# A vision block with a scan, attention and a quantised layer: the middle reordered, the first loads rearranged

### Which function is being tuned?

```python
# x (32, 3, 64, 64); 16 patches of 16x16 per image; D = 256, 16 heads of 16
h = patches(x) @ W.T + b + pos_emb                      # (32, 16, 256)

scores = (h @ Wg)[..., 0] + bg[0]
mask = top_k(scores, 4 of 16)
xn = layernorm(h, ln1_w, ln1_b)
q, kk, vv = xn @ Wq, xn @ Wk, xn @ Wv                   # one key and value head for 16 query heads
attn_out = softmax(q @ kk.T / 4) @ vv @ Wo
s = tanh(s @ A.T + xn[:, t] @ Wb); y[:, t] = s @ Wc + Dp * xn[:, t]      # scan over 16 tokens
x2 = h + (attn_out + y) * m + h * skip_gate * (1.0 - m)
block = x2 + gelu(layernorm(x2, ln2_w, ln2_b) @ W1 + b1) @ W2 + b2

h = layernorm(h + block)
hq = quantise_4_bits(h @ hadamard)
h = layernorm(h + hq @ ternary(weight).T)
```

### What does the change do?

The ln and b1 vectors are loaded as rows of one tile and turned into columns by one transpose. Positions and the patch bias move from ScalarE's DMA queue to SyncE's, behind the image chunks; the gate vectors move ahead of the key, value and query weights. The value blocks get a space of their own, shared with later operands, and no longer wait for the scores. `ternary_scales`, the scores, the shifts, the residual sums of the first two tiles, and the transposes and split of the ternary weights move to earlier places; mix_states(1) and (2) and three quarters of the high parts of W2 move to later ones. The gated rows go from GpSimd to ScalarE, the last low parts of W2 go behind the inverse root, and an activation with Gelu on one column is put ahead of the feed-forward part.

```diff
...
         blocks = sb("blocks", [P, HPC, B * T])
+        table = sb("table", [P, 1])
...
         had = sb("had", [P, C, D], F32R)
-        ln1w = sb("ln1w", [P, C])
-        ln1b = sb("ln1b", [P, C])
-        ln2w = sb("ln2w", [P, C])
-        ln2b = sb("ln2b", [P, C])
-        b1c = sb("b1c", [P, FJ])
+        param_rows = sb("param_rows", [4 * C + FJ, P])
+        params = sb("params", [P, 4 * C + FJ])
+        ln1w, ln1b, ln2w, ln2b = [params[:, i * C:(i + 1) * C] for i in range(4)]
+        b1c = params[:, 4 * C:]
         wg_row = sb("wg_row", [P, D])
...
         xn2, = carve(xn_space, (2, C, D))
-        xn_hi_space = sb("xn_hi_space", [P, C * R], F32R)
-        xn_lo_space = sb("xn_lo_space", [P, C * R], F32R)
-        (xn2_hi,), (xn2_lo,) = carve(xn_hi_space, (2, C, D)), carve(xn_lo_space, (2, C, D))
+        late_r = sb("late_r", [P, 4 * C * R], F32R)
+        xn2_hi, xn2_lo, h2T_hi, h2T_lo = carve(late_r, (2, C, D), (2, C, D), (NT, C, P), (NT, C, P))
+        v_blocks = late_r[:].bitcast(F32).rearrange("p (h n) -> p h n", h=HPC)
...
-        o_hi_space = sb("o_hi_space", [P, C * R], F32R)
-        o_lo_space = sb("o_lo_space", [P, C * R], F32R)
-        (h2T_hi,), (h2T_lo,) = carve(o_hi_space, (NT, C, P)), carve(o_lo_space, (NT, C, P))
         stats = sb("stats", [P, NT, 6])
...
         ld_w = [sem(f"ld_tok{c}") for c in range(CH)]
-        ld_ln, ld_wb, ld_wkv, ld_wq = sem("ld_ln"), sem("ld_wb"), sem("ld_wkv"), sem("ld_wq")
+        ld_param, params_T, params_ready = sem("ld_param"), sem("params_T"), sem("params_ready")
+        ld_wb, ld_wkv, ld_wq = sem("ld_wb"), sem("ld_wkv"), sem("ld_wq")
         ld_wc, ld_wo, ld_rows, ld_gates, ld_fw = sem("ld_wc"), sem("ld_wo"), sem("ld_rows"), sem("ld_gates"), sem("ld_fw")
...
                 sp.dma_start(x_in[:, c], x.rearrange("b c (i r) w -> c b i (r w)", i=NP)[c]).then_inc(ld_x[c], 16)
+            for i, src in enumerate((ln1_w, ln1_b, ln2_w, ln2_b)):
+                sp.dma_start(param_rows[i * C:(i + 1) * C], src.rearrange("(a p) -> a p", p=P)).then_inc(ld_param, 16)
+            sp.dma_start(param_rows[4 * C:], b1.rearrange("(a p) -> a p", p=P)).then_inc(ld_param, 16)
+            for k in range(TPT):
+                sp.dma_start(pos_rows[k * B:(k + 1) * B], tok_pos.rearrange("(t k) d -> k t d", k=TPT)[k]
+                             .partition_broadcast(B)).then_inc(ld_pos, 16)
+            sp.dma_start(tok_b_row[:], tok_b.partition_broadcast(P)).then_inc(ld_pos, 16)
             sp.dma_start(a_in[:], A.rearrange("(a p) n -> p a n", p=P)).then_inc(ld_a, 16)
             sp.dma_start(wb_in[:], Wb.rearrange("(a p) n -> p a n", p=P)).then_inc(ld_wb, 16)
-            for dst, src in ((ln1w, ln1_w), (ln1b, ln1_b), (ln2w, ln2_w), (ln2b, ln2_b)):
-                sp.dma_start(dst[:], src.rearrange("(a p) -> p a", p=P), allow_slow_non_contiguous=True).then_inc(ld_ln, 16)
+            sp.dma_start(bg_col[:], bg.partition_broadcast(P)).then_inc(ld_gates, 16)
+            sp.dma_start(sg_col[:], skip_gate.partition_broadcast(P)).then_inc(ld_gates, 16)
+            sp.dma_start(wg_row[:], Wg.rearrange("d a -> (d a)").partition_broadcast(P)).then_inc(ld_gates, 16)
             sp.dma_start(wk_in[:], Wk.rearrange("(a p) n -> p a n", p=P)).then_inc(ld_wkv, 16)
...
             sp.dma_start(cst[:, P:], consts[:, P:]).then_inc(ld_cst, 16)
-            sp.dma_start(bg_col[:], bg.partition_broadcast(P)).then_inc(ld_gates, 16)
-            sp.dma_start(sg_col[:], skip_gate.partition_broadcast(P)).then_inc(ld_gates, 16)
-            sp.dma_start(wg_row[:], Wg.rearrange("d a -> (d a)").partition_broadcast(P)).then_inc(ld_gates, 16)
             for dst, src in ((dp_row, Dp), (l1w_row, ln1_w), (l1b_row, ln1_b), (b2_row, b2)):
...
             sp.dma_start(w1_in[:], W1.rearrange("(a p) n -> p a n", p=P)).then_inc(ld_w1, 16)
-            sp.dma_start(b1c[:], b1.rearrange("(a p) -> p a", p=P), allow_slow_non_contiguous=True).then_inc(ld_w1, 16)
             sp.dma_start(w2_in[:], W2.rearrange("(a p) n -> p a n", p=P)).then_inc(ld_w2, 16)
-            sp.wait_ge(zeros_dve, 1)
-            sp.wait_ge(zeros_pool, 1)
+            sp.wait_ge(zeros_dve, 2)
+            sp.wait_ge(zeros_pool, 2)
             sp.wait_ge(k_rows_ready, 1)
...
-            sp.wait_ge(s_done, 2)
             sp.wait_ge(vsd_ready, 1)
...
                 rows = slice(e * T, (e + 1) * T)
-                sp.dma_start(blocks[rows, e], v_sd[rows].rearrange("p n d -> p (n d)")).then_inc(v_placed, 16)
+                sp.dma_start(v_blocks[rows, e], v_sd[rows].rearrange("p n d -> p (n d)")).then_inc(v_placed, 16)
...
                     pe.wait_ge(unit_lo, 8)
+                    pe.wait_ge(params_ready, 1)
                 else:
...
                 patch_product(k, 0)
+            pe.wait_ge(ld_param, 80)
+            tr(bank[7][:, 0:4 * C + FJ], param_rows[:, :], ident[0:4 * C + FJ, 0:4 * C + FJ]).then_inc(params_T, 1)
             for k in range(0, KT - 2):
...
                 pe.wait_ge(v_placed, 16 * HPC)
-                value_blocks = blocks[:].rearrange("p h (e t d) -> p h e t d", e=HPC, t=NT)
+                value_blocks = v_blocks.rearrange("p h (e t d) -> p h e t d", e=HPC, t=NT)
                 for b in range(16 * n, 16 * n + 16):
...
+            def ternary_transposes():
+
+                pe.wait_ge(tern_ready, 1)
+                for k in range(C):
+                    for a in range(C):
+                        ins = tr(bank[3][:, (2 * k + a) * P:(2 * k + a + 1) * P], tern[:, a, k * P:(k + 1) * P])
+                ins.then_inc(tern_T, 1)
+
...
             scan_step(8)
+            scores(0)
+            scan_step(9)
+            scores(1)
+            scan_step(10)
             mix_states(1)
-            scan_step(9)
-            scores(0)
-            scan_step(10)
-            scores(1)
             scan_step(11)
...
             scan_step(12)
-            mix_states(2)
+            ternary_transposes()
             probs_to_keys(1)
...
             heads_to_features(1)
+            mix_states(2)
             mix_heads(0)
...
-
-            pe.wait_ge(tern_ready, 1)
-            pe.wait_ge(x2_ready, 2)
-            for k in range(C):
-                for a in range(C):
-                    ins = tr(bank[4][:, (2 * k + a) * P:(2 * k + a + 1) * P], tern[:, a, k * P:(k + 1) * P])
-            ins.then_inc(tern_T, 1)
...
                         pe.wait_ge(w1_lo_ready, 8)
+                    if n == 3:
+                        pe.wait_ge(ternT_split, 1)
                     if n >= 4:
...
                 elif t == 1:
-                    pe.wait_ge(ternT_split, 1)
+                    pe.wait_ge(x2_ready, 2)
                 elif t == 2:
...
                 act.dma_start(w_in[:, c], tok_W.rearrange("(a p) (c f) -> p c a f", p=P, c=CH)[:, c]).then_inc(ld_w[c], 16)
-            for k in range(TPT):
-                act.dma_start(pos_rows[k * B:(k + 1) * B], tok_pos.rearrange("(t k) d -> k t d", k=TPT)[k]
-                              .partition_broadcast(B)).then_inc(ld_pos, 16)
-            act.dma_start(tok_b_row[:], tok_b.partition_broadcast(P)).then_inc(ld_pos, 16)
             act.wait_ge(ld_x[0], 16)
...
-            act.wait_ge(ld_ln, 64)
+            act.wait_ge(params_T, 1)
+            nc.scalar.copy(params[:, :], bank[7][:, 0:4 * C + FJ]).then_inc(params_ready, 1)
+            act.wait_ge(params_ready, 1)
...
             tanh_step(6)
-            weights_hi(ld_w1, 32, [(w1_hi[:, 0], w1_in[:, 0])], w1_hi_ready)
+            weights_hi(ld_w1, 16, [(w1_hi[:, 0], w1_in[:, 0])], w1_hi_ready)
             tanh_step(7)
...
             tanh_step(8)
-            weights_hi(ld_w1, 32, [(w1_hi[:, 1], w1_in[:, 1])], w1_hi_ready)
+            weights_hi(ld_w1, 16, [(w1_hi[:, 1], w1_in[:, 1])], w1_hi_ready)
+            def gated_rows(t):
+                act.wait_ge(mask_ready, 1)
+                nc.scalar.activation(hc[:, t], h[:, t], ACT.Copy, scale=c_rows[:, t:t + 1]).then_inc(hc_ready, 1)
+
...
             tanh_step(10)
+            gated_rows(0)
+            gated_rows(1)
             exp_half(1)
...
             copy_after(pT_done, 1, pT[:, 0:512], bank[6][:, :], pT_ready)
+            gated_rows(2)
             tanh_step(12)
-            down_weights_hi(2)
+            gated_rows(3)
             copy_after(pT_done, 2, pT[:, 512:1024], bank[7][:, :], pT_ready)
             tanh_step(13)
+            copy_after(tern_T, 1, ternT_hi[:].rearrange("p k n -> p (k n)"), bank[3][:, :], ternT_hi_s)
+            tanh_step(14)
+            down_weights_hi(2)
             down_weights_hi(4)
-            tanh_step(14)
-            down_weights_hi(6)
             tanh_step(15)
-            act.wait_ge(ld_cst, 16)
-            nc.scalar.copy(had[:].rearrange("p k n -> p (k n)"), hadamard).then_inc(had_ready, 1)
...
             heads(0)
-            copy_after(tern_T, 1, ternT_hi[:].rearrange("p k n -> p (k n)"), bank[4][:, :], ternT_hi_s)
```

(45 more changed lines are left out.)

### What does the profiler show before the change?

How to read it: one execution, slowest core, us unless ns; L and a number is a source line. 1 busy time by engine, 2 the same in 40 slices (tenths; PEclk the granted TensorE clock), 3 DMA queues, 4 the chain that set the end, 5 groups by cost and what they waited for, 6 DMA issues and landing times.

```text
span 112.6 us, 2775 instructions
## 1 busy us (share of the span) xinstructions
PE 87.4 (78%) x1092; PEld 74.3 (66%) x1092; DVE 67.9 (60%) x190; ACT 45.8 (41%) x103; POOL 58.2 (52%) x87
## 2 busy tenths in 40 slices
PE   4988998779899995687629912999999999954600
PEld 2448897667696584567328801998999999943400
DVE  5257853673737789364484507947954766996540
ACT  0294800422523653461700023589563892263300
POOL 7003275030699007999999992029862290552210
PEclk9999999999999999999996799599999999999555
DMA  3999998899982100120000000000000000002011
GB/s 86 377 319 304 228 250 96 88 163 378 293 258 62 24 6 6 38 55 9 0 0 0 0 3 0 0 0 6 0 6 0 0 0 3 0 5 79 15 44 49
DMA packets 9933, 9.15 MB, mean 81 GB/s; under 512 B 3648, under 2 KB 8896, under 8 KB 9920
## 3 DMA queue, kind: packets, MB, share of 16 engines
q1 hardware_dynamic: 8384, 7.52, 26.8%
q10 hardware_dynamic: 1536, 1.44, 4.4%
HBM read 7.91 MB, written 0.52 MB: 75 GB/s over the span
## 4 chain that ended last, share of the span: by engine, by line
PE 35%; POOL 23%; DVE 12%; SPq 12%; issue 6%; DMA 4%; ACT 3%; POOLq 1%; DVEq 0%
PE bank L348 28%; POOL w_lo L1297 5%; POOL w_lo L1338 4%; POOL ternary_space L1331 4%; DMA wg_row<-in_L_attn_Wg_dram 4%; SPq L298 4%; PE bank L340 3%; POOL x L1384 3%; POOL hb_space L1387 3%; DVE early L1129 2%; PE bank L450 2%; SPq L294 2%; SPq L301 2%; POOL rstd L1302 1%; SPq L302 1%
## 5 line engine op out<-in xcount | busy, mean ns | idle before, releaser
L348 PE MATMUL bank<-early_r 128*128 128x256 f32 x88 | 12.8, 295 | 1.2 <-DVE early_r L921 0.7
L348 PEld LDWEIGHTS bank<-early_r 128*128 128x128 f32 x88 | 11.4, 197 | 1.8 <-DVE early_r L921 1.0
L348 PE MATMUL bank<-proj_in,early 128*128 128x256 f32 x32 | 9.6, 455 | 3.2 <-DVE early L1022 3.2
L340 PE MATMUL bank<-cst,early 128*128 128x128 f32 x44 | 7.5, 288 | 5.3 <-DVE early L1129 3.9
L854 ACT ACTIVATE ff_space<-bank,b1c 128x256 f32<-128x256 f32 x16 | 8.1, 506 | 6.4 <-PE bank L348 6.4
L1307 POOL TENSOR_TENSOR rstd<-var,neg_half 128x1 f32<-128x1 f32 x7 | 3.9, 553 | 12.7 <-DVE var L1164 12.7
L340 PEld LDWEIGHTS bank<-cst,early 128*128 128x128 f32 x44 | 5.1, 146 | 7.5 <-DVE early L1129 4.3
L348 PEld LDWEIGHTS bank<-proj_in,early 128*128 128x128 f32 x32 | 6.9, 226 | 4.8 <-issue 3.4
L450 PEld LDWEIGHTS bank<-AT,early 128*32 128x32 f32 x240 | 4.3, 109 | 6.8 <-ACT early L775 3.6
L450 PE MATMUL bank<-AT,early 128*32 128x64 f32 x240 | 6.4, 224 | 2.7 <-ACT early L775 2.7
L775 ACT ACTIVATE early<-turned_rows 128x64 f32<-128x64 f32 x16 | 4.1, 256 | 10.6 <-DVE turned_rows L958 10.4
(11 more groups left out here) (141 smaller groups left out, 243.4 us busy)
## 6 DMA issues: line engine op xcount, KB each, us to landing
ff_space<-in_L_attn_W_dram SPq DMA_DIRECT2D x2, 1024.0 KB, 9.4
early<-in_x_dram SPq DMA_DIRECT2D x3, 512.0 KB, 7.1
early<-in_L_tok_W_dram ACTq DMA_DIRECT2D x3, 256.0 KB, 3.3
x<-in_L_tok_pos_emb_dram ACTq DMA_DIRECT2D x4, 128.0 KB, 8.9
out_dram<-early SPq DMA_DIRECT2D x4, 128.0 KB
cst<-in_consts_dram SPq DMA_DIRECT2D x1, 456.0 KB, 5.0
a_in<-in_L_attn_A_dram SPq DMA_DIRECT2D x1, 256.0 KB, 9.7
proj_in<-in_L_attn_Wb_dram SPq DMA_DIRECT2D x1, 256.0 KB, 10.9
```

Source lines behind the costliest of these rows:

```text
L340: return nc.tensor.transpose(dst, src, ident if identity is None else identity)
L348: ins = nc.tensor.matmul(dst, lhs[i][a], rhs[i][b], start=first and n == 0, stop=last and n == len(passes) - 1, skip_group_check=check)
```

### How fast was the old version?

| | us |
|---|---|
| median of 3 runs (lowest, highest) | 114.76 (113.72, 115.32) |
| profiled execution, its own time | 114.38 |
| span of the profile | 112.6 |
| TensorE (PE) busy | 87.4 (78%) |
| VectorE (DVE) busy | 67.9 (60%) |
| GpSimd (POOL) busy | 58.2 (52%) |
| ScalarE (ACT) busy | 45.8 (41%) |

### What was predicted before the run?

TensorE was taken as busiest, but idle behind other engines where the change acts. Savings of 7.8 us plus 1.3 for the clock minus 0.5 of costs made 8.6 us, so 106.2 us, range 103.0 to 109.8.

### Did it help?

Change in run time: -8.4%.

The changed kernel takes 105.09 us (median of 4 runs, 104.91 to 105.28) against 115.04 us (4 runs, 113.72 to 115.32) for the kernel before. The ratio is 0.916 with a 95% interval of 0.908 to 0.923. The profiled execution took 105.28 us and its span is 103.5 us, 9.1 us less than before.

A forecast was written before the change was run, and what follows sets the result against it.

The forecast's parts named there:

- The head: Before the first score: loading the gate row earlier saves 1.2 of the 1.72 us VectorE waits for it.
- The value blocks: Middle, products of a batch half: value blocks in their own buffer start about 5 us sooner, removing a 1.2 us wait.
- The head copy: Middle, VectorE's copy of the heads: gated rows on ScalarE and residual sums inside the scan free it, 2.0 us.
- The inverse root: Second variance: its inverse root follows at once instead of waiting behind GpSimd's weight splits, 3.4 us.
- The clock: Stretch after TensorE's nearly closed gaps: less of it runs at the lower clock, 1.3 us gained.
- The costs: New transpose, copies on ScalarE, and scores one scan step closer to the key blocks: 0.5 us taken back.
- four main terms: Gate row, value blocks, copy of the heads and second inverse root: savings of 1.2, 1.2, 2.0 and 3.4 us, together 7.8.
- The route to no gain: Late positions and parameters delay patch rows, loads and scan, giving back about 7 us: 113.5 us; chance within 2%: 0.05.

### Why was the prediction right, and which steps of it were not?

The main cause of the 9.9 us (medians 115.04 and 105.09) is that GpSimd was taken off the path of the middle, in two ways at once: its list of work ahead of the second norm's inverse root ended early enough, and VectorE's residual sums were moved away from a place where one of them could be held up beside a long run of GpSimd's. With only the ternary scales early, the gated rows on ScalarE and two residual sums inside the scan, the kernel took 107.88 us against 115.31, 7.4 us less. How the gated rows and the sums share in that was not run. The rest of the change (loads, value space, order of scores and products) brings the difference between that and the changed kernel.

**The head: 1.2 us predicted from the gate row loaded earlier.** VectorE's wait for the row is gone, and the first scan turn came 1.45 us earlier. The wait was rightly named, but how well the sizes agree is in part luck: over the profiled kernels the first turn came at 24.29 to 25.24 us with the old loads and at 22.84 to 24.33 us with the new ones. With the load part alone the turn and the inverse root came 1.3 us earlier, but the time was 0.996 of before (0.989 to 1.002), so a gain of its own isn't shown.

**The value blocks: 1.2 us.** The scan step that had waited took 1.74 us and not 3.13, 1.39 us less. Right in the whole; but with this part alone the time didn't fall (ratio 1.010, 1.001 to 1.020), for the wait for GpSimd's gated rows grew to 2.54 us. The terms do not add independently: a wait ahead of another engine's later one is worth nothing until that one is gone.

**The head copy: 2.0 us, because the residual sums ahead of it waited for GpSimd's gated rows.** The size was right, 2.03 us. The mechanism named was half of it. The prediction counted sums that wait for their input; it did not see that a sum can also be held while it runs. With the ternary scales moved early and nothing else, the gated rows were ready in time, and one sum stayed open for 5.91 us beside eight unbroken weight splits; the copy came at 61.33 us, later than before (57.29), and the kernel gained nothing (ratio 1.000, 0.995 to 1.006). With the sums alone put back in the changed kernel one stayed open for 3.48 us and the copy came 3.96 us after the last scan turn and not 0.83. The time rose from 105.09 to 109.28 us, with one run of four at 106.95; in the profiled run 1.5 us of the 4.3 us more stood ahead of the scan. Moving the sums into the scan is what makes the earlier end of the list pay.

**The inverse root: 3.4 us, by following its variance at once.** It follows after 0.08 us where it was 3.36 us late. Right. The last pair of splits didn't have to move behind it for that: with all eight ahead of the root, in the kernel with only the scales, the gated rows and the sums moved, it also followed at once, and GpSimd had stood idle for 3.07 us. With the ternary part alone put back the root is 3.34 us behind its variance again, and the kernel takes 109.65 us.

**The clock: 1.3 us gained, because TensorE's gaps would be nearly closed. This step failed.** From the root to the end the changed kernel takes 46.65 us, 0.91 more than before. A gap of 2.08 us stayed ahead of the feed-forward transposes, and behind it the clock was at 1.2 GHz for some 6.8 us, 4.8 us of it under the feed-forward products. The kernel before had two such stretches ahead of its tail, each about half as long (around 60 to 63 and 70 to 73 us), and the first of them lay where TensorE wasn't on the path, since the root waited for GpSimd anyway. Summed over windows, the clock that is missing there is 1.7 and 1.7 us in the kernel before and 3.4 us in the changed one; what changed is how much of it lies on the path. The change itself took the filler out of the gap, the four ternary transposes, and put it into the scan. The kernel with only those three moves (scales, gated rows, sums) still has them there: a gap of 1.24 us, full clock up to the tail, and 44.49 us from the root to the end. But the filler alone doesn't decide it. With only the ternary scales moved early the same transposes stood there, the gap was 1.25 us, and the clock fell all the same, for 3.4 us. With the sums put back in the changed kernel there was no filler, and yet the gap was 1.14 us, the clock held and the rest took 44.58 us. Against these two kernels whose clock held there, the changed one needs 2.1 us more from the root to the end; what brings the clock down stays open, and the one move was not run by itself. The Trainium skill, TensorE: Matmul & The Clock Gate, "Part 1", says that the throttled state is the default and activity releases it; the trace agrees, in that the stretches at the lower level named here follow an idle one and end under work.

**The costs: 0.5 us for the transpose, ScalarE's copies and scores nearer the key blocks. Mis-sized, and for another reason.** The scores didn't wait. From turn(0) to turn(9) the scan took 1.40 us more, since the last operation of the mask now stands ahead of turn(9) and VectorE was slower at the mask beside GpSimd's ternary rows (877 ns and not 247 for four columns). With the ternary part put back, and GpSimd idle there, that operation took 0.29 us and this stretch 17.46 us and not 18.57. What the transpose and the copies cost wasn't run.

**Not in the sum at all:** the steps from turn(9) to turn(13) became 2.47 us shorter (8.47 to 6.00). It takes both the scales out of this part of VectorE's order and the scores and shifts a step earlier: with the scales moved alone it was 8.02 us, with the ternary part put back in the changed kernel 7.82. Likewise the stretch from the head copy to the variance became 0.78 us shorter (its twenty products took 4.55 us at full clock, 6.24 us before, partly at the lower one). Even if this is put down to the clock term, that comes out at +0.13 us (0.91 - 0.78) and not at -1.3.

So the four main terms, 7.8 us, measured 8.15 (1.45 + 1.39 + 2.03 + 3.28). The clock came out at +0.91 for -1.3 and turn(9) at +1.40 for +0.5, which the 3.25 us that weren't counted (2.47 + 0.78) outweigh: the span fell by 9.1 us where 8.6 was predicted, and the median is 105.09 us for 106.2. The total was met in part by luck: its errors cancel. The route to no gain that was named, positions and parameters landing late, did not come: the positions were in use at 12.41 us, 2.3 us sooner.

### What carries over to other kernels?

When one engine's list gates the path, ask what its work will run beside once it moves: a GpSimd list that ended 6.1 us sooner (60.72 and not 66.86 us) gained nothing while a VectorE operation with two SBUF inputs stood held beside its last run. Don't add up the waits of a stretch as if each were worth its length; with the value wait alone removed the time stayed, since a later wait for another engine took it up. A gap on TensorE can cost more than its length: here 2.08 us of idleness stood ahead of 6.8 us at half clock. But it can't be read off the length: gaps of 1.24 and 1.25 us in two other kernels were followed by none and by 3.4 us of it. So take a gain by the clock into a forecast only with a wide margin.

### What did the runs show of the hardware?

One VectorE `scalar_tensor_tensor` of 256 columns with two SBUF inputs takes 0.39 to 0.47 us at its shortest. Beside GpSimd's `tensor_tensor` it took 0.9 us in some places, but 3.48 us and 5.91 us in others, each time until GpSimd's run of operations had ended. In the changed kernel two such sums did interleave with the splits (1.81 us for both, 52.24 us on), and the two that were moved took 0.39 and 0.58 us although GpSimd was busy all the while, so being beside such a run is not enough. What decides between the two stays open.

Tiny operations suffer too: the same operation on four columns took 854 to 880 ns in the four kernels where GpSimd added up the ternary rows beside it, and 246 to 290 ns in the four where GpSimd stood idle. In each of the first four it ended 0.02 to 0.03 us after that one sum of GpSimd's (41.50 and 41.47 us in the changed kernel).
